# Linear attention worked by halves of the features, its output product made transposed and centred, and the weight work around it re-ordered

### What does this kernel compute?

```python
def reference(x, ctx_1024, ...):
    x = x + xattn(layernorm(x), ctx_1024)      # 16 heads of 64, softmax over 257 keys, then Wo, bo
    x = x + linear_attn(layernorm(x))
    return x + ffn(layernorm(x))

def linear_attn(x, Wq, Wk, Wv, Wo):            # 32 steps, 16 heads of 16
    q, k, v = proj(Wq), proj(Wk), proj(Wv)
    qf, kf = softplus(q) + 1e-6, softplus(k) + 1e-6
    # causal: kv and z are running sums over t of kf (x) v and kf
    out_t = (qf_t . kv_t) / (qf_t . z_t + 1e-6)
    return out @ Wo.T

def ffn(x):
    scores = softmax(x @ gate_w.T)             # 8 experts, the top 2 kept
    combine = top2(scores) / (sum of top2 + 1e-20) * 2.5
    g = silu(x @ w_gate[e]) * (x @ w_up[e])    # every expert, 352 wide
    return sum_e combine[e] * (g @ w_down[e]) + (silu(x @ sw_gate) * (x @ sw_up)) @ sw_down
```

### What was edited?

The query and key projections are made half of the features by half (both for 128 features, then both for the other 128) and not queries first. Softplus becomes the larger of the input and `ln(1 + exp(min(input, 40)))`, with the capped value and the query features in PSUM. The eight masked query copies of each half give way to two (even and odd heads), as the scores are made in 32-row bands of TensorE. The scores and numerators of the two halves come in another order. VectorE centres the output weights ahead of the stage, GpSimd the rows `x2`; TensorE then makes the centred sum directly in transposed form (two products with the identity and four with the weights, of 128 columns each), and the untransposed `y` after it. Two high parts of chunk 3 go ahead of the features on ScalarE, later ones are shifted, and the loads of chunks 6 and 7 wait for `y` and not for the cross-attention's output. The router's small tiles and the steps of the inverse root move to PSUM. Fillers are up to 512 columns wide and fewer.

```diff
-HIGH_AFTER = {1: ((5, 1), (5, 2)), 2: ((6, 0), (6, 1)), 3: ((6, 2), (7, 0)), 4: ((7, 1), (7, 2)),
-              5: ((8, 0), (8, 1)), 6: ((8, 2), (9, 0)), 7: ((9, 1), (9, 2))}
-WARM = {"start": 9, "norm": 8, "features": 7, "mask": 1, "halves": 1, "divide": 3, "copy": 2, "center": 4}
-QX_BY = {"vector": ((0, 4), (4, 8)), "scalar": ((7, 8), (2, 4)), "pool": ((4, 7), (0, 2))}
-QX_COUNT = {"vector": (1, 2), "scalar": (1, 3), "pool": (1, 2)}
+HIGH_AFTER = {1: ((5, 2), (6, 0)), 2: ((6, 1), (6, 2)), 3: ((7, 0), (7, 1)), 4: ((7, 2), (8, 0)),
+              5: ((8, 1), (8, 2)), 6: ((9, 0), (9, 1)), 7: ((9, 2),)}
+WARM = {"start": 9, "norm": 8, "features": 3, "mask": 1, "divide": 2, "copy": 1, "center": 1}
...
-        O_BANK, LIN_BANK, V_BANK = 1, (6, 3), 7
-        SC_BANK, PV_BANK, Y_BANK = (0, 2), (1, 4), 3
+        O_BANK, LIN_BANK, V_BANK = 1, (6, 7), 5
+        SC_BANK, PV_BANK, Y_BANK = 0, (4, 5), 6
         ROWS_BANK = ((0, 3), (2, 5), (4, 5))
-        OT_BANK, LOG_BANK, DOWN_BANK = (5, 0), 7, 6
+        OT_BANK, LOG_BANK, DOWN_BANK = (7, 0), 7, 6
...
-                    sp.wait_ge(o_made, 1)
+                    sp.wait_ge(y_made, 1)
...
-            pool.wait_ge(feat_ready, 1)
-            for et, (lo, hi) in enumerate(QX_BY["pool"]):
-                nc.gpsimd.tensor_tensor(qx[et][:, lo:hi], feat[:, 0, et, None, :].broadcast_to([P, hi - lo, P]),
-                                        of_head[:, lo:hi, None].broadcast_to([P, hi - lo, P]), ALU.mult
-                                        ).then_inc(qx_ready["pool"], 1)
+            pool.wait_ge(rows_kept, 1)
+            pool.wait_ge(xT_made, 2 * KC)
+            nc.gpsimd.tensor_tensor(xn[:], x2[:], mv[:, 1, 0:1].broadcast_to([P, D]), ALU.subtract
+                                    ).then_inc(x2_centred, 1)
...
-                for h in range(*heads):
-                    nc.scalar.activation(qx[et][:, h, :], feat[:, 0, et, :], ACT.Identity, scale=of_head[:, h:h + 1]
-                                         ).then_inc(qx_ready["scalar"], 1)
+            high(3, 0)
+            high(3, 1)
+            for et in range(KC):
+                rest = ps[:, LIN_BANK[et], 2 * P:4 * P]
+                act.wait_ge(capped, et + 1)
+                nc.scalar.activation(rest, rest, ACT.Exp).then_inc(soft_exp, 1)
+                act.wait_ge(soft_exp, et + 1)
+                nc.scalar.activation(soft[:, et, :], rest, ACT.Ln, bias=1.0).then_inc(soft_log, 1)
             act.wait_ge(v_made, 1)
             act.wait_ge(masks, PADS)
             copy(vaug[:, :, 0:LD], ps[:, V_BANK, 0:D].rearrange("p (h e) -> p h e", e=LD)).then_inc(v_ready, 1)
-            for i in range(PIECES):
-                high(3, i)
+            act.wait_ge(q_soft, 2)
+            act.wait_ge(parity_ready, 1)
+            for j in range(2):
+                nc.scalar.activation(qp[:, 1, j, :], ps[:, LIN_BANK[1], 2 * P:3 * P], ACT.Identity,
+                                     scale=parity[:, j:j + 1]).then_inc(qp_ready["scalar"], 1)
+            high(3, 2)
             for i in range(2):
                 high(4, i)
             act.wait_ge(oT_made, 1)
             copy(oT[:, 0, :], ps[:, OT_BANK[0], 0:P]).then_inc(oT_ready["scalar"], 1)
+            for kc in range(KC):
+                act.wait_ge(yT_made, kc + 1)
+                copy(x3_h[:, kc, :], ps[:, ROWS_BANK[2][kc], 0:P]).then_inc(x3_high, 1)
+            guess(2)
             high(4, 2)
             high(5, 0)
-            guess(2)
-            for kc in range(KC):
-                act.wait_ge(xT_made, 2 * KC + kc + 1)
-                copy(x3_h[:, kc, :], ps[:, ROWS_BANK[2][kc], 0:P]).then_inc(x3_high, 1)
             act.wait_ge(log_shift, 1)
-            nc.scalar.activation(rl[:, 1, :], rl[:, 0, :], ACT.Exp, accum_out=rsm[:, 1:2]).then_inc(log_exp, 1)
+            nc.scalar.activation(rl[:, 1, :], rl[:, 0, :], ACT.Exp, accum_out=rsum_e[:]).then_inc(log_exp, 1)
...
             act.wait_ge(ln_root, 3)
             silu(0)
+            high(5, 1)
...
+            dve.wait_ge(ld["lw"], 16)
+            st.link(V.tensor_reduce(lwo_mean[:, :, 0], lw[:, 3], AX.X, ALU.add))
+            st.link(V.tensor_scalar(lwo_mean[:, :, 1], lwo_mean[:, :, 0], 1.0 / D, None, ALU.mult))
+            V.tensor_tensor(lwo_c[:], lw[:, 3], lwo_mean[:, :, 1:2].broadcast_to([P, KC, D]), ALU.subtract
+                            ).then_inc(lwo_centred, 1)
...
-            def head_queries(et):
-                lo, hi = QX_BY["vector"][et]
-                V.tensor_tensor(qx[et][:, lo:hi], feat[:, 0, et, None, :].broadcast_to([P, hi - lo, P]),
-                                of_head[:, lo:hi, None].broadcast_to([P, hi - lo, P]), ALU.mult
-                                ).then_inc(qx_ready["vector"], 1)
-            dve.wait_ge(lin_made, 2)
-            V.tensor_scalar(fm[:, 1], bank3(LIN_BANK[1], 4)[:, 0:KC], 0.0, None, ALU.max).then_inc(relu_done, 1)
-            dve.wait_ge(fa_abs, 1)
-            V.tensor_scalar(fm[:, 0], bank3(LIN_BANK[0], 4)[:, 0:KC], 0.0, None, ALU.max).then_inc(relu_done, 1)
-            dve.wait_ge(relu_done, 2)
-            for j in range(2):
-                dve.wait_ge(ln_f, j + 1)
-                V.scalar_tensor_tensor(feat[:, j].rearrange("p k t -> p (k t)"),
-                                       fm[:, j].rearrange("p k t -> p (k t)"), EPS, fa[:, 2, j * D:(j + 1) * D],
-                                       ALU.add, ALU.add).then_inc(feat_ready, 1)
-                if j == 0:
-                    dve.wait_ge(feat_ready, 1)
-                    head_queries(0)
-            head_queries(1)
-            dve.wait_ge(masks, ALL_MASKS)
-            for et in range(KC):
+            def cap(et):
+                dve.wait_ge(lin_made, et + 1)
+                V.tensor_scalar(ps[:, LIN_BANK[et], 2 * P:4 * P], ps[:, LIN_BANK[et], 0:2 * P], SOFT_CAP, None, ALU.min
+                                ).then_inc(capped, 1)
+            def features(et):
+                dve.wait_ge(soft_log, et + 1)
+                z = ps[:, LIN_BANK[et], 0:2 * P]
+                V.scalar_tensor_tensor(kf[:, et, :], soft[:, et, P:2 * P], EPS, z[:, P:2 * P],
+                                       ALU.add, ALU.max).then_inc(kf_ready, 1)
+                V.scalar_tensor_tensor(ps[:, LIN_BANK[et], 2 * P:3 * P], soft[:, et, 0:P], EPS, z[:, 0:P],
+                                       ALU.add, ALU.max).then_inc(q_soft, 1)
+            def masked(et):
+                dve.wait_ge(masks, ALL_MASKS)
                 dve.wait_ge(sc_made, et + 1)
-                V.tensor_tensor(am[:, et], ps[:, SC_BANK[et], 0:D].rearrange("p (h t) -> p h t", t=T),
-                                causal[:, None, :].broadcast_to([P, LH // KC, T]), ALU.mult).then_inc(am_ready, 1)
+                V.tensor_tensor(am[:, et].rearrange("p (r j) t -> p r j t", j=2),
+                                ps[:, SC_BANK:SC_BANK + 4, 2 * T * et:2 * T * et + 2 * T
+                                   ].rearrange("p r (j t) -> p r j t", t=T),
+                                causal[:, None, None, :].broadcast_to([P, 4, 2, T]), ALU.mult).then_inc(am_ready, 1)
+            cap(0)
+            cap(1)
+            features(0)
+            dve.wait_ge(parity_ready, 1)
+            dve.wait_ge(q_soft, 1)
+            V.tensor_tensor(qp[:, 0], ps[:, LIN_BANK[0], None, 2 * P:3 * P].broadcast_to([P, 2, P]),
+                            parity[:, :, None].broadcast_to([P, 2, P]), ALU.mult).then_inc(qp_ready["vector"], 1)
+            features(1)
+            masked(0)
+            masked(1)
             for et in range(KC):
                 dve.wait_ge(pv_made, et + 1)
                 nd = ps[:, PV_BANK[et], 0:LH // KC * LV].rearrange("p (h e) -> p h e", e=LV)
...
             for kc in range(KC):
                 dve.wait_ge(x3_high, kc + 1)
                 V.tensor_tensor(x3_l[:, kc, :], ps[:, ROWS_BANK[2][kc], 0:P], f32(x3_h[:, kc, :]), ALU.subtract
                                 ).then_inc(x3_low, 1)
+            dve.wait_ge(y_made, 1)
+            moments(2, ps[:, Y_BANK, 0:D])
+            half_variance(2)
             inverse_root(2)
...
...
-                for _ in range(n):
-                    mm(ps[:, bank, 0:P], ident[:], ident[:], start=True, stop=True)
+                for at in range(0, n, 4):
+                    wide = min(4, n - at)
+                    mm(ps[:, bank, 0:wide * P].rearrange("p (i c) -> p i c", c=P), ident[:],
+                       ident[:, None, :].broadcast_to([P, wide, P]), start=True, stop=True)
...
-            for j in range(2):
-                for et in range(KC):
+            for et in range(KC):
+                for j in range(2):
                     for kc in range(KC):
-                        if j == 0 and et == 0 and kc == 1:
+                        if et == 0 and j == 0 and kc == 1:
                             pe.wait_ge(xT_ready["vector"], 2)
-                        ins = mm(ps[:, LIN_BANK[j], et * P:(et + 1) * P], lw[:, j, kc, et * P:(et + 1) * P],
```

(133 more changed lines are left out.)

### What did one profiled run look like?

The page is one execution under the profiler, slowest core; times in us unless marked ns, Lnnn a source line. Parts: engine busy times, 40 slices in busy tenths (PEclk is TensorE's granted clock), DMA queues, the critical chain, the costliest instruction groups (busy, mean ns, idle before and its releaser), DMA issues.

```text
span 112.3 us, 2433 instructions; the slowest of 8 cores (109.8 to 112.3 us)
## 1 busy us (share of the span) xinstructions
PE 103.0 (92%) x940; PEld 92.3 (82%) x940; DVE 58.0 (52%) x161; ACT 61.1 (54%) x139; POOL 77.4 (69%) x75
## 2 busy tenths in 40 slices
PE   4939999979999999999997978989999999999990
PEld 4919998758889898887995956969989999999990
DVE  0430048799868959640317395368972344313431
ACT  4100029353739677997602599464559668664520
POOL 5300019899999495789994079999507999999900
PEclk9999999999999999999999999999999999999999
DMA  3799997999899617400799999700003910000001
GB/s 54 55 254 401 190 293 178 315 367 349 275 332 352 258 49 253 173 0 0 259 292 278 299 286 381 311 7 6 0 0 105 347 61 0 6 0 0 0 0 47
DMA packets 5564, 19.18 MB, mean 171 GB/s; under 512 B 1073, under 2 KB 2866, under 8 KB 4018
## 3 DMA queue, kind: packets, MB, share of 16 engines
q1 hardware_dynamic: 5410, 19.03, 54.0%
q10 hardware_dynamic: 144, 0.00, 0.1%
HBM read 18.90 MB, written 0.13 MB: 170 GB/s over the span
## 4 chain that ended last, share of the span: by engine, by line
PE 71%; DVE 16%; DMA 6%; issue 2%; ACT 2%; SPq 0%
PE ps L954 7%; DMA wq<-in_wqT 6%; PE ps L956 6%; PE ps L955 6%; PE ps L979 6%; PE ps L1024 4%; PE ps L1234 4%; PE ps L1229 4%; PE ps L1228 4%; PE ps L1070 4%; PE ps L993 3%; PE ps L1139 3%; PE ps L1084 3%; PE ps L1244 3%; PE ps L1027 2%; PE ps L1152 2%
## 5 line engine op out<-in xcount | busy, mean ns | idle before, releaser
L493 POOL TENSOR_TENSOR fw_l<-fw_raw,fw_h 128x768 fp32r<-128x768 f32 (+2 forms) x30 | 50.2, 1717 | 7.5 <-ACT fw_h L521 7.5
L521 ACT ACTIVATE fw_h<-fw_raw 128x768 fp32r<-128x768 f32 (+2 forms) x30 | 21.9, 791 | 0.0
L928 DVE TENSOR_TENSOR hT_l<-ps,hT_h 128x384 fp32r<-128x384 f32 (+1 forms) x10 | 5.3, 530 | 16.2 <-ACT hT_h L521 16.1
L1228 PE MATMUL ps<-fw_h,x_h 128*128 128x384 f32 (+1 forms) x38 | 13.3, 351 | 0.2 <-ACT x_h L521 0.2
L962 PE MATMUL ps<-ident 128*128 128x128 f32 x70 | 11.4, 318 | 1.6 <-POOL ident L435 1.6
L1229 PE MATMUL ps<-fw_l,x_h 128*128 128x384 f32 (+1 forms) x38 | 12.6, 333 | 0.0
L962 PEld LDWEIGHTS ps<-ident 128*128 128x128 f32 x70 | 10.6, 228 | 2.2 <-POOL ident L435 1.6
L559 ACT ACTIVATE ps<-ps,mx 128x257 f32<-128x257 f32 x16 | 7.1, 447 | 5.8 <-DVE mx L768 3.7
L657 ACT ACTIVATE sg<-ps,lnt 128x384 f32<-128x384 f32 (+1 forms) x10 | 5.4, 555 | 7.9 <-PE ps L1234 6.1
L1234 PE MATMUL ps<-fw_h,x_l 128*128 128x384 f32 (+1 forms) x38 | 9.7, 336 | 0.0
L453 POOL COPY bkd<-bk_sb 64x8 f32<-64x8 f32 x2 | 0.4, 194 | 12.2 <-DMA bk_sb<-in_bk 12.2
(11 more groups left out here) (149 smaller groups left out, 246.8 us busy)
## 6 DMA issues: line engine op xcount, KB each, us to landing
fw_raw<-in_ffn SPq DMA_DIRECT2D x9, 1152.0 KB, 12.5
ct<-in_ctxT SPq DMA_DIRECT2D x4, 258.0 KB, 12.1
wq<-in_wqT SPq DMA_DIRECT2D x2, 512.0 KB, 7.6
wk<-in_wk SPq DMA_DIRECT2D x2, 512.0 KB, 10.0
cn<-in_ctx SPq DMA_DIRECT2D x4, 256.0 KB, 10.3
wv<-in_wvT SPq DMA_DIRECT2D x1, 1024.0 KB, 15.0
wo<-in_woT SPq DMA_DIRECT2D x1, 1024.0 KB, 15.2
lw<-in_lwT SPq DMA_DIRECT2D x1, 1024.0 KB, 17.2
```

Of the source, the lines that this page charges most:

```text
L493: nc.gpsimd.tensor_tensor(fw_l[s][:, w], fw_raw[s][:, w], f32(fw_h[s][:, w]), ALU.subtract).then_inc(fw_low, 1)
L521: return nc.scalar.activation(dst, src, ACT.Identity)
L1228: mm(dst, x3_h[:, kc, :], weights(fw_h, kc), start=kc == 0, stop=False)
```

### What were the times without the change?

| | us |
|---|---|
| time, median of 3 runs | 113.39 (113.02 to 114.33) |
| the profiled execution | 114.13 |
| its span on the slowest core (core 2) | 112.3 |
| spans of the other cores | 109.8 to 110.7 |
| TensorE matmuls busy | 103.0 (92%) |
| VectorE busy | 58.0 (52%) |
| ScalarE busy | 61.1 (54%) |
| GpSimd busy | 77.4 (69%) |
| share of TensorE in the chain that ended last | 71% |
| share of VectorE in it | 16% |

### Faster or slower?

Faster: a run takes 3.3% less time than it did.

The kernel after took 110.14 us (median of 6 executions, 109.18 to 119.64) where the kernel before, run beside it, took 114.06 us. The ratio is 0.967, with a 95% interval of 0.959 to 0.975; it leaves out the executions in which the cores of one die were disturbed, the medians do not. Its profiled execution took 110.12 us.

The account below looks back on a forecast made before the run. The prediction took TensorE as full from the first expert product on, led by a 13.7 us serial chain with no engine full. Savings of 1.1, 1.6 and 1.1 us sum to 3.8, giving 109.6 us (range 108.5 to 111.2).

Parts of the forecast that it names:

- First term: First projection to second scores: features by halves, fewer masked copies; 6.1 us to become 5.0, so 1.1 us less.
- Second term: Second scores to transposed rows: numerators back to back, fewer fillers; 4.9 us to become 3.3, so 1.6 us less.
- Third term: Output product to first expert product: transposed product replaces moments, centring, transposes; 2.8 us to become 1.7, so 1.1 less.
- the experts' own 34 us would stay: Expert products: TensorE is full from the first one on, so their 34 us stay and the end moves with their start.
- GpSimd, which makes the weights' low parts, could take the gain back: Last GpSimd run, 14 pieces in 21.46 us: expected to keep ahead, chunk 3 starting about 5 us sooner, one piece fewer.
- The strongest way to end slower: Early high parts hold ScalarE until chunk 3 lands; late chunks 6 and 7 starve ScalarE, then GpSimd: 115 us.

### Why was the prediction right?

**Main cause.** The kernel is faster because the serial chain of the linear attention, from its first projection to the first expert product, takes 10.31 us and not 13.72. These 3.41 us are the bulk of the 3.66 us that lie between the two kernels from the first projection to the last addition. Behind it TensorE is at work almost without a gap (busy for 34.05 of 34.32 us before, 34.03 of 34.07 after), so each microsecond taken from the chain comes off the end. The prediction of 109.6 us (108.5 to 111.2) met 110.14 us; against the 113.39 us on record for the kernel before that is a ratio of 0.967, and 0.967 was measured. That the sum came so close is in part luck: the prediction took 3.8 us from this chain, the chain gave 3.41, and 0.25 came from a place that the prediction did not count. Its three lengths after the change, 5.0, 3.3 and 1.7 us, sum to 10.0 where 10.31 was measured, and the third one holds the error.

**First term, the features made half by half, up to the second scores: 1.1 us said, 1.21 measured.** Most of it is that the features of the first half start when half of the projections is done. With VectorE's first step, the cap at 40, held until both halves were there, the stretch to the first expert product took 11.20 us, 0.89 us more. What the prediction left out is a condition for all of this. In the kernel after, GpSimd works on the weights' low parts while VectorE makes the features, and this is free only because one operand of the feature steps lies in PSUM. With both in SBUF one 0.29 us step took 1.88 us, ending when GpSimd's piece did, and the stretch 11.92 us. The Trainium skill, "SBUF — State Buffer", section "SBUF: two separate sides", says that a VectorE operation with two SBUF inputs and a GpSimd operation that reads SBUF lock each other out of a shared port pair for the whole instruction; the trace agrees (1.88 us beside GpSimd, 0.29 us for the same form without it).

**Second term, from the second scores to the transposed rows: 1.6 us said, 1.37 measured.** The numerators of the two halves now run back to back, where the identity products of `x2` and a filler (0.63 and 0.22 us in the chain of the kernel before) stood between them. The length after was forecast well (3.3 us said, 3.35 measured); the one before had been taken as 4.9 us, up to the start of the output product in the chain, and up to the copied rows it is 4.72. The scores in 32-row bands and the smaller number of query copies were not run by themselves, so how this term and the rest of the first divide among them is argued from the trace only.

**Third term, from the transposed rows over the output product to the first expert product: 1.1 us said, 0.83 measured.** This is the term most off. The prediction gave the transposed product 0.5 us and put the old output product and a filler behind it, 1.7 us in all. But a filler stood ahead of the transposed product until 70.05, and all eight of its matmuls came behind that filler, 0.89 us, with the old output product (0.87 us) after them: from the copied rows at 69.71 the first expert product is 2.08 us away. With the old tail of moments, centring and transposes put back alone the stretch took 10.91 us, so the new form alone is worth 0.60 us.

**That the experts' own 34 us would stay: nearly.** They became 0.25 us shorter. The router's one-number addition had taken 1.88 us beside GpSimd and takes 0.28 us from PSUM, and TensorE's wait of 0.24 us for the first hidden part is gone with it. This is read from the two traces; no run changed the router alone.

**That GpSimd, which makes the weights' low parts, could take the gain back and keeps ahead because it starts earlier and has a piece fewer at the end: it kept ahead, but that reason was not needed.** The prediction read its 14 pieces in 21.46 us as just ahead of their use. With ScalarE's high parts in their old places GpSimd again did 14 pieces in 21.42 us, ending at 102.57 (101.63 in the kernel after), and the experts took the same 34.08 us. Its run had moved forward with the stage: it started 9.62 us after the first expert product before the change (84.94 and 75.32) and 9.27 us after it here (81.15 and 71.88). The order of the high parts is worth only 0.21 us, on ScalarE, where five of them stood ahead of the copy of the transposed rows. The strongest way to end slower that the prediction named, ScalarE and GpSimd starved of weights, did not come: in the timeline after, ScalarE's two early high parts fill 61.23 to 62.80 us, inside its wait for the first cap, and no high part waits for the late loads of chunks 6 and 7. What the later loads bring was not tried.

**The fillers, which the prediction counted as part of each term, are a second condition.** With the old counts in the kernel after, the end moves by 1.45 us; with the new counts in the kernel before, TensorE's clock falls and the time rises by 3.0%. What five changes to the kernel after cost up to the last addition (the first cap held, the old tail, the old order of high parts, the old filler counts, the features in SBUF: 0.91, 0.51, 0.22, 1.45 and 1.6 us) sums to 4.7 us against the 3.66 us of the whole: they depend on each other, and none can be read as a share of it.

### What carries over to other kernels?

Where one engine is full up to the end, look for the stretch before it in which none is, and count it instruction by instruction: three estimates from durations of the trace came within 0.3 us each. In such a count, ask also what stands ahead of each product in its engine's order; that was the largest error here. A filler cost 0.22 us each once the work behind it was ready, and was needed as long as it was not; so shorten the waits first and then take fillers out, and look at the granted clock after each step. Where VectorE steps must run beside GpSimd, try them with an operand in PSUM (0.29 us here in place of 1.88).

### What did the runs show of the hardware that I had not expected?

TensorE's clock fell though TensorE had never been idle for a whole stretch. In the kernel before with fewer fillers it had been busy for 1.21 us of a 3.00 us stretch (its longest wait was 1.49 us), the granted clock was 0.74 in the next 3 us and 0.50 (1.2 GHz) in those behind, although it was then busy for 2.93 and 3.00 us. In the kernel before as it is, with 2.14 us busy in the same place, it stayed at 1.00 (2.4 GHz). Of eight cores with equal work, one kept its clock until past the first expert product (stretch 13.27 us against 15.8 to 16.9 us). With the features in SBUF it fell on two cores of eight, after 1.30 us busy of 3.00, and stayed at 1.00 on another one after the same 1.30 us. The Trainium skill, "TensorE: Matmul & The Clock Gate", section "What's actually happening", says that the clock is set by how busy the engine has been of late, and that only the two levels exist; the rows agree, with 0.50 and 1.00 as the levels and what lies between them as stretches that hold both.

One lost clock costs more than the stage that loses it. In the run with fewer fillers the granted clock had risen to 0.95 by 77.7 to 80.7 us and was 0.50 again in 80.7 to 83.7 us, inside the experts, which took 35.57 us on this core and not 34.32.
